# Two convolution taps per matmul from one doubled buffer, with the softplus moved to VectorE

**Profile.** One profiled execution on the slowest core, in us unless ns is written; L12 is line 12 of the kernel. 1 busy time (PEld: TensorE's weight loads), 2 busy tenths in 40 slices (PEclk: granted clock), 3 DMA queues, 4 the chain that ended last, 5 costly groups with the idle time before them and its releaser, 6 DMA issues.

```text
span 2312.3 us, 88852 instructions; the slowest of 8 cores (2304.9 to 2312.3 us)
## 1 busy us (share of the span) xinstructions
PE 2081.8 (90%) x32731; PEld 1519.2 (66%) x33044; DVE 1347.8 (58%) x3018; ACT 1160.0 (50%) x2114; POOL 1524.2 (66%) x3085
## 2 busy tenths in 40 slices
PE   1489999999999999999999999999999999999985
PEld 0377666766766766676676667667667666767762
DVE  4145666656666566665666666666565666656653
ACT  0255555555555555555555555555555555555541
POOL 0366676676677677667667766766766676676652
PEclk9999999999999999999999999999999999999997
DMA  9300001101100110110110011011001001101000
GB/s 205 68 2 21 30 29 39 39 21 39 39 30 30 39 39 21 39 39 21 39 39 30 30 39 39 21 39 39 27 33 39 32 28 39 39 21 39 30 20 28
DMA packets 22819, 85.39 MB, mean 37 GB/s; under 512 B 4202, under 2 KB 4202, under 8 KB 21888
## 3 DMA queue, kind: packets, MB, share of 16 engines
q1 hardware_dynamic: 21312, 72.04, 8.8%
q0 software_dynamic: 1088, 7.67, 2.0%
HBM read 53.80 MB, written 33.55 MB: 38 GB/s over the span
## 4 chain that ended last, share of the span: by engine, by line
PE 28%; POOLq 22%; issue 20%; DVE 13%; ACT 7%; POOL 5%; another core or an unknown queue 2%; DVEq 2%; ACTq 1%; DMA 0%; SPq 0%
PE D L309 12%; PE D L300 6%; POOLq L969 4%; POOLq L945 3%; PE TR L325 3%; DVE st L721 3%; POOLq L971 3%; POOLq L943 3%; POOLq L961 3%; ACT hT L807 2%; DVE qt L695 2%; DVE gate L649 2%; ACT kvt L910 2%; DVE og L702 2%
## 5 line engine op out<-in xcount | busy, mean ns | idle before, releaser
L300 PE MATMUL D<-wf,hT 128*128 128x512 bf16 x1860 | 451.3, 384 | 19.6 <-issue 10.0
L802 ACT ACTIVATE hb<-xr,rs 128x1024 bf16<-128x1024 f32 x192 | 238.6, 1243 | 283.5 <-POOL rs L946 281.4
L300 PEld LDWEIGHTS D<-wf,hT 128*128 128x128 bf16 x2048 | 189.2, 99 | 194.8 <-issue 15.0
L309 PE MATMUL D<-hT,wg 128*128 128x128 bf16 x4096 | 249.7, 219 | 32.4 <-DVE gate L649 32.4
L309 PEld LDWEIGHTS D<-hT,wg 128*128 128x128 bf16 x4096 | 229.8, 98 | 66.5 <-issue 60.7
L309 PE MATMUL D<-hT,wq 128*128 128x128 bf16 x4096 | 252.8, 220 | 0.0
L836 ACT ACTIVATE EE<-PP 128x512 bf16<-128x512 f32 x256 | 152.7, 596 | 189.9 <-PE PP L378 169.2
L309 PEld LDWEIGHTS D<-hT,wq 128*128 128x128 bf16 x4096 | 234.1, 98 | 2.6
L300 PE MATMUL D<-wp,og 128*128 128x512 bf16 x899 | 214.8, 379 | 20.0 <-issue 20.0
L325 PE MATMUL TR<-ident_s,hb 128*128 128x128 bf16 x1536 | 120.0, 222 | 120.0 <-ACT hb L802 70.4
L636 DVE TENSOR_TENSOR xr<-xr,D 128x512 f32<-128x512 f32 x256 | 174.2, 680 | 80.5 <-PE D L300 80.2
(11 more groups left out here) (168 smaller groups left out, 4678.0 us busy)
## 6 DMA issues: line engine op xcount, KB each, us to landing
xr<-x SPq DMA_DIRECT2D x64, 512.0 KB, 3.4
out<-xr SPq DMA_DIRECT2D x64, 512.0 KB, 3.2
xr<-ffn_WT SPq DMA_DIRECT2D x5, 512.0 KB, 11.4
wq<-wqT POOLq DMA_DIRECT2D x1, 2048.0 KB, 27.2
wg<-wgT POOLq DMA_DIRECT2D x1, 2048.0 KB, 40.3
wp<-wpT POOLq DMA_DIRECT2D x1, 2048.0 KB, 53.5
dg<-ffn_WT SPq DMA_DIRECT2D x2, 512.0 KB, 12.9
wkv<-wkvT POOLq DMA_DIRECT2D x1, 1024.0 KB, 14.5
```

Of the source, the lines that this page charges most:

```text
L300: i = e.matmul(out=D[b][:, :], lhsT=act_T[:, cb, :], rhs=w[:, cb * C + nh * 512: cb * C + (nh + 1) * 512], start=(cb == 0), stop=(cb == 7))
L309: i = e.matmul(out=D[b][:, blk * 128:(blk + 1) * 128], lhsT=w[:, cb * width + (first + blk) * 128: cb * width + (first + blk + 1) * 128], ...
L802: e.activation(out=hb[k][:, :], in_=xr[n % XB][:, :], func=Act.Identity, scale=rs[k][:, 1:2], bias=rs[k][:, 2:3]).then_inc(s_hb[k], 1)
```

**Timings so far.**

- time, median of 3 runs: 2312.56 us (2310.99 to 2501.33)
- profiled execution: 2314.18 us, span of its slowest core 2312.3 us
- busy, TensorE matmul: 2081.8 us (90%)
- busy, GpSimd: 1524.2 us (66%)
- busy, VectorE: 1347.8 us (58%)
- busy, ScalarE: 1160.0 us (50%)
- convolution matmuls, 128x128 by 128x128: 3072, 207.4 us busy
- evictions into `raw`, 128x512: 192, mean 597 ns
- chain that ended last: PE 28%, POOLq 22%, issue 20%, DVE 13%, ACT 7%, POOL 5%
- longest waits of TensorE, 480 to 1920 us: for ACT kvt 33.8 us in 42 waits; for DVE gate 23.1 us in 42; issue 20.4 us in 128

**Computes.**

```python
x = x + 0.5 * ffn(layernorm(x))     # ffn(h) = h @ (W + low-rank).T + b, 1024 x 1024
x = x + attn(layernorm(x))
x = x + 0.5 * ffn(layernorm(x))

# attn: H = 16 query heads, 4 key/value heads, D = 64, K = 4 taps
def short_conv(u, w):               # depthwise and causal, in the time direction
    up = pad(u, K - 1 zeros in front)
    return sum(w[:, j] * up[:, j:j + T, :] for j in range(K))
q = short_conv(x @ Wq.T, cwq); k = short_conv(x @ Wk.T, cwk); v = short_conv(x @ Wv.T, cwv)
beta = sigmoid(x @ Wbeta.T + b_beta)
gk = -exp(A_log) * softplus(x @ Wgk.T + dt_bias)
g = silu(x @ Wgate.T)
# q, k normalised; for each token:
S = S * exp(gk); S = S + beta * k (v - k S)^T; o = q S / 8
y = (rmsnorm(o) * rms_w * g) @ Wproj.T
```

**Patch.** The softplus moves from GpSimd to VectorE, in 13 small operations set between VectorE's other ones, each with a wait for the one before; GpSimd keeps the spreading of the result (`spread_gk`). The two buffers `raw` become one buffer, `taps`: it holds, for each head (64 channels), the projection in the lower 64 partitions and once more in the upper 64, one token further on. One matmul then does two taps of one head, with a 128x64 weight and an output of 64 partitions. ScalarE writes each projection group with four evictions of 64 partitions by 512 instead of one of 128 by 512. The three columns that carry over to the next tile are copied before `Dm` and no longer at the end of GpSimd's period. In the prologue six small constants are loaded by ScalarE's queue instead of late on SyncE's, and the large weights wait for one weight block fewer; SyncE's loads of x are spread over the periods.

```diff
-        dg = sb("dg", [128, 48 * 128], BF16)
+        dg = sb("dg", [128, 48 * 64], BF16)
+        taps = sb("taps", [128, 2, 12, 132], BF16)
...
             def conv(kind, n, first):
+
                 b = open_group(kind, n)
                 for blk in range(4):
-                    for j in range(4):
-                        i = e.matmul(out=D[b][:, blk * 128:(blk + 1) * 128],
-                                     lhsT=dg[:, ((first + blk) * 4 + j) * 128: ((first + blk) * 4 + j + 1) * 128],
-                                     rhs=raw[n % 2][:, first + blk, j:j + 128], start=(j == 0), stop=(j == 3))
+                    for pair in range(2):
+                        for h in range(2):
+                            col = (first + blk) * 4 + 2 * h + pair
+                            i = e.matmul(out=D[b][h * 64:(h + 1) * 64, blk * 128:(blk + 1) * 128],
+                                         lhsT=dg[:, col * 64:(col + 1) * 64], rhs=taps[:, h, first + blk, 2 * pair:2 * pair + 128],
+                                         start=(pair == 0), stop=(pair == 1))
...
+            def softplus(a, k):
+
+
+                if not live(a):
+                    return
+                if k == 0:
+                    e.wait_ge(s_zact, upto(a))
+                    i = e.tensor_scalar_add(out=spd[:, :], in0=ey[:, :], scalar1=2.0)
+                else:
+                    e.wait_ge(s_sp, 13 * a + k)
+                if k == 1:
+                    i = e.reciprocal(out=spr[:, :], in_=spd[:, :])
+                elif k == 2:
+                    i = e.tensor_tensor(out=spy[:, :], in0=ey[:, :], in1=spr[:, :], op=Alu.mult)
+                elif k == 3:
+                    i = e.tensor_tensor(out=spy2[:, :], in0=spy[:, :], in1=spy[:, :], op=Alu.mult)
+                elif k == 4:
+                    i = e.tensor_scalar_mul(out=spv[:, :], in0=spy2[:, :], scalar1=ATANH[5])
+                elif 5 <= k <= 9:
+                    i = e.scalar_tensor_tensor(out=spv[:, :], in0=spv[:, :], scalar=ATANH[9 - k], in1=spy2[:, :],
+                                               op0=Alu.add, op1=Alu.mult)
+                elif k == 10:
+                    i = e.scalar_tensor_tensor(out=spv[:, :], in0=spv[:, :], scalar=1.0, in1=spy[:, :],
+                                               op0=Alu.add, op1=Alu.mult)
+                elif k == 11:
+                    i = e.scalar_tensor_tensor(out=spv[:, :], in0=spv[:, :], scalar=2.0, in1=zr[:, :],
+                                               op0=Alu.mult, op1=Alu.add)
+                elif k == 12:
+                    i = e.tensor_tensor(out=gkf[:, :], in0=spv[:, :], in1=bgrow[:, 8:12], op=Alu.mult)
+                i.then_inc(s_sp, 1)
+
+            def decay_parts(a):
+                e.wait_ge(s_sp, 13 * (a + 1))
+                e.wait_ge(s_pb, upto(a - 1))
+                e.wait_ge(s_R, upto(a - 1))
+                e.tensor_copy(out=gkh[:, :], in_=gkf[:, :]).then_inc(s_gkh, 1)
+                e.tensor_scalar(out=beta[:, :], in0=thb[:, :], scalar1=1.0, scalar2=0.5, op0=Alu.add,
+                                op1=Alu.mult).then_inc(s_beta, 1)
+
+            def decay_rest(a):
+                e.wait_ge(s_gkh, upto(a))
+                e.tensor_tensor(out=gkl[:, :], in0=gkf[:, :], in1=gkh[:, :], op=Alu.subtract).then_inc(s_gk, 1)
...
-                    e.wait_ge(s_beta, upto(a - 1))
-                    e.wait_ge(s_gk, upto(a - 1))
+                    e.wait_ge(s_zact, upto(a - 1))
...
+                softplus(a, 0)
                 if live(q):
                     s_level(q, 2)
+                softplus(a, 1)
                 if live(s):
                     t_of(s, 0)
+                softplus(a, 2)
+                if live(s):
                     u_of(s, 1)
+                softplus(a, 3)
                 if live(q):
                     s_level(q, 3)
+                softplus(a, 4)
                 if live(w):
                     residual("wp0", w, 0)
+                softplus(a, 5)
                 if live(s):
                     state(s, 1)
+                softplus(a, 6)
                 if live(q):
                     s_level(q, 4)
+                softplus(a, 7)
                 if live(w):
                     e.drain()
                     e.bn_stats(out=st["3"][:, 0:6], in_=xr[w % XB][:, 0:512])
                     residual("wp1", w, 1)
+                softplus(a, 8)
                 if live(q):
                     s_level(q, 5)
+                softplus(a, 9)
                 if live(w):
                     e.drain()
                     e.bn_stats(out=st["3"][:, 6:12], in_=xr[w % XB][:, 512:1024])
+                    softplus(a, 10)
                     stats("3", w)
+                else:
+                    softplus(a, 10)
+                softplus(a, 11)
+                softplus(a, 12)
                 if live(s):
                     t_of(s, 1)
+                if live(a):
+                    decay_parts(a)
+                if live(s):
                     e.wait_ge(s_ssqo, upto(s))
                     e.wait_ge(s_c, upto(s - 1))
                     e.tensor_scalar_add(out=vv[:, :], in0=SB[:, 384:400], scalar1=4.096e-14).then_inc(s_v, 1)
+                if live(a):
+                    decay_rest(a)
...
+            for name, t_sb in [("id2", id2), ("triI", triI), ("triA", triA), ("maskI", maskI), ("maskN", maskN),
+                               ("sel2", sel2)]:
+                e.dma_start(out=t_sb[:, :], in_=dr[name][:, :]).then_inc(ldm, 16)
...
             def raw_of(kind, n, first):
                 b = bank_of(kind, n)
                 e.wait_ge(s_dfull[b], nth(kind, n) + 1)
-                e.activation(out=raw[n % 2][:, first:first + 4, 3:131], in_=D[b][:, :], func=Act.Copy)
+                for u in range(2):
+                    for h in range(2):
+                        e.activation(out=taps[64 * u:64 * (u + 1), h, first:first + 4, 3 - u:131 - u],
+                                     in_=D[b][64 * h:64 * (h + 1), :], func=Act.Copy)
                 e.drain().then_inc(s_dfree[b], 1)
...
-                    if a >= 2:
-                        e.wait_ge(s_halo, upto(a - 2))
+                    e.wait_ge(s_dg, 1)
+                    e.wait_ge(s_halo, upto(a - 1))
                     raw_of("kv", a, 8)
                     e.wait_ge(s_z, upto(a))
                     e.wait_ge(s_gk, upto(a - 1))
                     e.wait_ge(s_beta, upto(a - 1))
+                    e.activation(out=zr[:, :], in_=z8[:, 0:4], func=Act.Relu)
...
-            def softplus_of(a):
...
+            def spread_gk(a):
+                e.wait_ge(ldm, 16 * 6)
+                e.wait_ge(s_gk, upto(a))
+                e.wait_ge(s_pa, upto(a - 1))
+                e.tensor_tensor(out=Rh[:, :, :], in0=over_heads(maskI[:, :]), in1=hh(gkh[:, :]), op=Alu.mult)
+                e.tensor_tensor(out=Rl[:, :, :], in0=over_heads(maskI[:, :]), in1=hh(gkl[:, :]),
+                                op=Alu.mult).then_inc(s_R, 1)
...
+                if live(a):
+                    spread_gk(a)
...
+                    e.wait_ge(s_kvc, upto(a))
+                    e.wait_ge(s_qc, upto(a))
+                    e.tensor_copy(out=taps[:, :, :, 0:3], in_=taps[:, :, :, 128:131]).then_inc(s_halo, 1)
                     e.wait_ge(s_Dx, upto(a))
...
```

More of the change, by code:

```diff
@@ L83, in host_layout @@
     cw = np.concatenate([g["L0_attn_cwq"][perm], g["L0_attn_cwk"], g["L0_attn_cwv"]], axis=0)
-    m["cw"] = np.ascontiguousarray(cw.reshape(12, 128, 4).transpose(1, 0, 2).reshape(128, 48))
+    m["cw"] = np.ascontiguousarray(cw.reshape(12, 2, 64, 2, 2).transpose(4, 2, 0, 1, 3).reshape(128, 48))
     m["rms2"] = np.ascontiguousarray(np.tile(g["L0_attn_rms_w"], 2)[:, None])
@@ L156, in build_program @@
         rs = {k: sb("rs" + k, [128, 4], F32) for k in "123"}
-        raw = [sb(f"raw{i}", [128, 12, 131], BF16) for i in range(2)]
         kvc = [sb(f"kvc{i}", [128, 4, 128], BF16) for i in range(2)]
@@ L167, in build_program @@
         thb = sb("thb", [128, 4], F32)
-        sp_ = [sb(f"sp{i}", [128, 4], F32) for i in range(6)]
+        zr = sb("zr", [128, 4], F32)
+        spd, spr, spy, spy2, spv = [sb("sp" + n, [128, 4], F32) for n in ("d", "r", "y", "y2", "v")]
         gkf = sb("gkf", [128, 4], F32)
@@ L220, in build_program @@
         s_x1, s_x3 = [sem(n) for n in ("s_x1", "s_x3")]
-        s_bg, s_z, s_zact, s_gk, s_R, s_beta = [sem(n) for n in ("s_bg", "s_z", "s_zact", "s_gk", "s_R", "s_beta")]
+        s_bg, s_z, s_zact, s_sp, s_gkh, s_gk, s_R, s_beta = [
+            sem(n) for n in ("s_bg", "s_z", "s_zact", "s_sp", "s_gkh", "s_gk", "s_R", "s_beta")]
         s_raw, s_halo, s_kvc, s_qc, s_th, s_gate, s_k2, s_q2 = [
@@ L260, in build_program @@
         WFB = [D[0], D[1], O[0], O[1]] * 4
-        stage = [xb[:, :]] + [xr[i][:, :] for i in range(1, XB)] + [dg[:, i * 2048:(i + 1) * 2048].bitcast(F32) for i in range(2)]
+        stage = [xb[:, :]] + [xr[i][:, :] for i in range(1, XB)] + [
```

(41 more changed lines are left out.)

**Effect.** Slower: a run takes 9.8% more time than it did.

The changed kernel takes 2540.61 us, against 2311.77 us before on the same measure: 1.0983 times as long, with a 95% interval of 1.0952 to 1.1014. It is slower by 229 us. Some executions of either kernel show a lower clock on the cores of one die or of both and take longer; the ratio leaves them out. The profiled execution took 2539.11 us, the span of its slowest core was 2537.4 us, and TensorE's mean granted clock on that core was 0.963 of full speed, where it had been 0.989.

The account below looks back on a forecast made before the run. TensorE was taken to bound the steady loop; -1.3 - 1.0 + 1.3 + 0.3 + 0.9 = +0.2 us a period, plus 0.3 us for VectorE, gave +32 us over 64 tiles, less 5 us of prologue: 2338 us, range 2270 to 2400 us.

Parts of the forecast that it names:

- shorter convolution: TensorE's three convolution groups: each sixteen matmuls would take 0.64 us instead of 1.08 us, saving 1.3 us a period.
- kvt wait: TensorE's 0.97 us wait for kvt would go, as the third normalisation comes earlier with the softplus off GpSimd.
- moved softplus: VectorE, with 13 softplus operations between the level sums: 0.3 us a period added.
- four evictions each for kv and q0: TensorE's waits at the levels: 1.3 us new at level 2 and perhaps 0.3 us at later levels, a period.
- four evictions for q1: Group f10 reuses the bank of q1; four evictions need about 2.5 us, so f10 comes 0.9 us later.
- stretches at half clock: TensorE's clock: the prediction's sum held no term for it.
- The length of an eviction: ScalarE: halving partitions saves nothing, operations follow each other in 0.49 us, so each of three evictions grows by 1.5 us.
- The wait at level 2: TensorE at level 2: 0.4 us of slack against 1.5 us and one more small operation, a new 1.3 us wait.
- Level 3 and later: TensorE at the levels after level 2: perhaps 0.3 us added a period.
- The f10 term: Group f10 began 1.63 us after q1's matmuls ended; four evictions need about 2.5 us, so 0.9 us later.
- The prologue: Start of the kernel: with its constants loaded first, it may give back 5 us.

**Why the prediction was wrong.**

The forecast was 2338 us, 2270 to 2400 us, at a period 0.5 us longer; measured were 2540.6 us and a period 3.47 us longer on average. The prediction named the right mechanism for the loss: the added evictions hold up TensorE at the levels and ahead of f10. It failed in the sizes, and it had no term for the clock. Its sum can be set beside the runs, in us a period:

| | forecast | measured |
|---|---|---|
| shorter convolution, kvt wait, moved softplus | -1.3 - 1.0 + 0.3 = -2.0 | -1.3 (33.91 to 32.63, mean periods, with single evictions) |
| four evictions each for kv and q0 | 1.3 + 0.3 = 1.6 | 2.26 |
| four evictions for q1 | 0.9 | 1.59 |
| stretches at half clock | 0 | 0.92 |
| sum | +0.5 | +3.5 |

The step that failed is the price of the added evictions: 2.5 us a period in the sum, where the runs show 3.85 us and 0.92 us of half clock behind it. About 2.3 of the 3.0 us that the forecast lacked lie there, and 0.7 us in savings that did not come.

**The main cause** is that ScalarE evicts each projection group in four instructions of 64 partitions instead of one of 128. Put alone into the kernel before, which took 2313.75 us, the four evictions brought its profiled execution to 2507.82 us (2518.11 us by the median of four), 194 to 204 of the 229 us. Taken out of the changed kernel alone, they brought it from 2540.6 to 2236.5 us, below the kernel before. They hold up TensorE at two places of each period: the levels, whose evictions stand behind those of kv and q0 in ScalarE's queue (1.61 and 0.41 us in the trace), and f10, which needs the bank of q1 (1.53 us).

**The shorter convolution** was forecast by the rows of another group with the same shape, sixteen matmuls with 128x64 weights and alternating output halves in 0.64 us. That was right: the group takes 0.64 us for 1.08 us. The Trainium skill, TensorEngine Tiling (Array Packing), section Key Properties, says that different tiles of the array can run matmuls in parallel; the trace agrees, as the matmuls of the two halves start in pairs 3 to 4 ns apart, one pair about every 56 ns. But the sum took all three savings, 1.3 us a period, as gains. With single evictions the new convolution made the period only 0.47 us shorter than the softplus alone did (32.61 for 33.08 us). It brought g0 forward by 0.94 us, but the start of g1 from that of f11 is bound by a chain over VectorE, GpSimd and ScalarE to the gate and took 9.31 us for 9.17 us; the wait for the gate went from 0.66 to 1.13 us, and g1 came only 0.46 us earlier.

**The length of an eviction** was half right. That halving the partitions saves nothing held: 592 ns for 597 ns. That four follow each other in 0.49 us each, like the neighbours in the timeline of before, did not: they took 2.41 us, 0.60 us each, so each group's eviction grew by 1.8 us and not by 1.5 us.

**The wait at level 2** was sized at 1.3 us and measured 1.61 us, which is about the 1.8 us just named and 0.1 to 0.2 us of the added small operation, less the slack of 0.4 us that the prediction read. Level 3 and later were sized at 0.3 us and measured 0.41 us. The step was right, its terms too small: with single evictions for q1 alone, four for kv and q0 cost 2.26 us a period for the 1.6 us forecast.

**The f10 term** was wrong in kind. The prediction reckoned how much later f10 would start after q1, 0.9 us, and that start already had the shorter convolution group cq0 in it; the sum then subtracted that group's 0.44 us once more. The term should have been 1.3 us by its own numbers. It also read the start of f10 from a row of seven matmuls, 1.63 us behind q1. The group has eight, the row's first record is missing, and a matmul of it takes 0.2 us, so f10 started about 1.4 us behind q1; in the changed kernel it starts 2.67 us behind. Four evictions for q1 alone cost 1.59 us a period.

**The kvt wait** (of the transposes behind f11) **and the softplus on VectorE** were booked together as -1.0 + 0.3 = -0.7 us a period, 45 us over 64 tiles. The softplus moved alone took the kernel before to 2268.0 us, 45 us less, so this part of the forecast came true in its sum. Its terms were off both ways: the wait of 0.97 us was that of one period, and over many it was 0.8 us (33.8 us in 42 waits); the gate wait, that of g1 for VectorE to empty the bank of g0, for which the sum had no term, grew by some 0.15 us (23.1 us in 42 waits to 30.7 us in 43); and the thirteen operations made no wait of TensorE for VectorE's level sums. With the short convolution on top, still with single evictions, it reached 1.13 us (49.5 us in 44 waits); in the changed kernel it is 1.08 us (42.0 us in 39).

**The clock was left out of the sum.** In 33 of 58 periods TensorE ran for about 3.4 us at 0.50 of its clock, 1.2 GHz, nearly always from around the start of f10, and such a period took 38.07 us for 36.46 us. Over 58 periods that is 53 us (37.38 less 36.46 us, times 58). With 32 repeated matmuls laid into the wait ahead of f10 the kernel went from 2540.6 to 2487.4 us and a long period was left in 1 of 58. The prediction counted waits as if a wait cost its own length. The Trainium skill, TensorE: Matmul & The Clock Gate, section HAM oscillation, describes a kernel whose clock falls again at each recurring wait and whose next matmuls run at half rate; the trace agrees in kind, in 33 of 58 periods here. It differs in size: the waits of that kernel are put at about 3 to 5 us, and in these 58 periods none was over 1.9 us.

**The prologue** was expected to give back 5 us. The first projections of the attention started at 90.40 us for 94.13 us, 3.7 us sooner, but the four periods of the filling pipeline that follow lost more: the fifth started at 233.59 us for 213.49 us. With the four evictions put alone into the kernel before, it started at 231.89 us, so most of that loss is theirs too.

**What to carry to other kernels.**

Before an engine is given more instructions because it is idle half of the time, read what stands behind them in its queue and which buffer they hold: here ScalarE was 50% busy, and three groups of three added instructions cost 194 us when put alone into the kernel before and 304 us in the changed one. A saving on the engine that sets the pace counts only as far as no other chain bounds the stretch it lies in, and it must be subtracted once: write each wait as a wait, not as a shift of a start that already holds other terms. Take a wait from many periods, not from one: 0.97 us in the row was 0.8 us on average. When the sum adds idle time on TensorE at several places close together, the clock gets a term of its own.

**What was unexpected of the hardware.**

- A ScalarE operation from PSUM on 64 partitions by 512 took 592 ns, one on 128 by 512 took 597 ns: in these two forms halving the partitions saved nothing.
- Operations of ScalarE that follow each other overlapped by 0.1 us in most rows (starts 0.49 us apart for 0.60 us each), and the four evictions of one group did not (0.60 us each), whether they wrote one tile or two. Reading one bank in a row is not the reason by itself: in the kernel before, four operations of 128 partitions in a row read the same bank of PP and overlap by 0.1 us; two of them:

```profile
1221.30 0.17 ACT L854 ACTIVATE eGx<-PP 128x8 f32<-128x8 f32 x1
1221.36 0.17 ACT L855 ACTIVATE dec<-PP 128x4 f32<-128x4 f32 x1
```

  Nor is it one half-height operation: the first of the four starts 0.48 us behind the full-height one ahead of it (1215.33 and 1214.85 us in ScalarE's timeline after). What is left, half-height operations behind one another or something else, the runs do not tell.
- TensorE's clock fell often only with two waits of 1.61 us (level 2) and 1.53 us (ahead of f10), whose ends lie 12.8 us apart: in 25 to 35 of 58 periods on the eight cores. With the wait at level 2 alone it fell in 1 to 3 of 58, with one of 1.75 us ahead of f10 alone in 2 to 4 of 58, and with 1.61 and 0.85 us in 1 or 2 of 58. With waits of 1.51 and 1.30 us, in the kernel before with the four evictions alone, it was 0 or 1 of 58; that kernel differs in its convolution too. A few tenths of a microsecond of idle time decided over 1.6 us of period.
